# Two-lane decoder: the front of each pass made a stream of its own

**Profiler page.** One profiled execution on the slowest core, in us unless ns is written; L12 is line 12 of the kernel. 1 busy time (PEld: TensorE's weight loads), 2 busy tenths in 40 slices (PEclk: granted clock), 3 DMA queues, 4 the chain that ended last, 5 costly groups with the idle time before them and its releaser, 6 DMA issues.

```text
span 943.1 us, 17002 instructions
## 1 busy us (share of the span) xinstructions
PE 825.2 (87%) x6194; PEld 543.0 (58%) x6194; DVE 717.5 (76%) x1704; ACT 575.4 (61%) x1180; POOL 439.3 (47%) x453
## 2 busy tenths in 40 slices
PE   1699997999999978789987999898999998877998
PEld 0445564655877732467863445565677774335776
DVE  3877876987787589787778788678878757979763
ACT  0348866886657553456643879596855756444672
POOL 4346554764553225553333566456655420555420
PEclk9889998999999999899986999998999999999998
DMA  7610000000000000000000000000000000000000
GB/s 102 145 34 1 1 2 1 2 1 2 1 1 1 1 1 0 1 1 1 7 18 0 1 2 1 1 2 1 2 2 1 1 1 1 0 1 1 2 7 17
DMA packets 30733, 8.69 MB, mean 9 GB/s; under 512 B 20451, under 2 KB 30267, under 8 KB 30651
## 3 DMA queue, kind: packets, MB, share of 16 engines
q1 hardware_dynamic: 25904, 7.23, 3.7%
q10 hardware_dynamic: 4747, 0.37, 0.4%
HBM read 6.55 MB, written 1.05 MB: 8 GB/s over the span
## 4 chain that ended last, share of the span: by engine, by line
PE 50%; DVE 29%; ACT 9%; issue 7%; POOL 4%; SPq 1%; DMA 0%; DVEq 0%; POOLq 0%; ACTq 0%
PE psum L800 7%; PE psum L808 6%; PE psum L951 5%; PE psum L970 4%; DVE nmax L1524 4%; PE psum L939 4%; ACT room_p L1270 4%; DVE scratch L1704 3%; DVE sm L1699 3%; PE psum L977 3%; PE psum L821 3%; DVE wide_k L1621 2%; DVE stat L1651 2%; DVE sm L1708 2%; PE psum L785 2%
## 5 line engine op out<-in xcount | busy, mean ns | idle before, releaser
L1920 POOL TENSOR_TENSOR room_p<-room_p,rrec 128x1024 f32<-128x1024 f32 (+3 forms) x128 | 159.4, 1253 | 101.8 <-DVE rrec L1528 101.3
L1270 ACT ACTIVATE room_p<-psum,nmax 128x512 f32<-128x512 f32 x256 | 173.4, 705 | 14.5 <-DVE nmax L1524 14.3
L1524 DVE TENSOR_REDUCE nmax<-psum 128x2 f32<-128x1024 f32 x128 | 153.9, 1209 | 25.5 <-PE psum L800 25.5
L1961 POOL TENSOR_TENSOR rstd<-var_eps,minus_half 128x2 f32<-128x2 f32 x96 | 67.5, 703 | 179.4 <-DVE var_eps L1662 166.5
L1979 POOL TENSOR_TENSOR scratch<-scratch,sm 128x616 f32<-128x616 f32 x64 | 78.1, 1229 | 104.2 <-DVE sm L1710 104.2
L800 PE MATMUL psum<-wide_k,wide_q 32*128 32x512 f32 x512 | 106.8, 644 | 16.2 <-DVE scratch L1540 8.1
L808 PEld LDWEIGHTS psum<-ident,room_p 128*128 128x128 f32 x640 | 70.3, 143 | 47.1 <-issue 30.8
L808 PE MATMUL psum<-ident,room_p 128*128 128x128 f32 x640 | 86.4, 282 | 2.8 <-DVE room_p L1540 2.6
L970 PE MATMUL psum<-wide_k,wide_q 128*128 128x308 f32 x256 | 80.2, 445 | 4.6 <-ACT wide_q L1466 2.2
L1400 ACT ACTIVATE wide_v<-psum 77x1024 f32<-77x1024 f32 x64 | 64.0, 1012 | 28.8 <-PE psum L977 28.6
L977 PE MATMUL psum<-ident,scratch 128*77 128x128 f32 x512 | 68.1, 277 | 8.0 <-POOL scratch L1979 5.0
(11 more groups left out here) (259 smaller groups left out, 1686.9 us busy)
## 6 DMA issues: line engine op xcount, KB each, us to landing
x_in<-in_x_dram SPq DMA_DIRECT2D x8, 128.0 KB, 2.3
li_a<-in_L_xattn_a_li_w_dram SPq DMA_DIRECT2D x4, 256.0 KB, 4.4
out_dram<-x SPq DMA_DIRECT2D x8, 128.0 KB, 1.8
wq_a<-in_L_xattn_a_wq_dram SPq DMA_DIRECT2D x2, 256.0 KB, 3.6
wo_a<-in_L_xattn_a_li_w_dram SPq DMA_DIRECT2D x2, 256.0 KB, 4.0
wide_o<-in_L_ffn_w_dram SPq DMA_DIRECT2D x2, 256.0 KB, 4.1
moe_w<-in_L_ffn_w_dram SPq DMA_DIRECT2D x2, 256.0 KB
wk_a<-in_L_xattn_a_wk_dram SPq DMA_DIRECT2D x1, 256.0 KB, 4.9
```

The source lines that it names most:

```text
L1270: ins = A(p_ring[:, n % P_RING, g, :], ps[:, k, :], ACT.Exp, bias=nmax[b][:, n % 2, g:g + 1], accum_out=rsum[b][:, n % 2, g:g + 1])
L1524: V.tensor_reduce(nmax[b][:, n % 2, 2 * p:2 * p + 2], ps, AX_X, ALU.max, negate=True).then_inc(*by("row_max", n, p))
L1920: G.tensor_tensor(part_p, part_p, last(rrec[b][:, n % 2, 2 * p:2 * p + 2], T - (n % NT) * P), ALU.mult).then_inc(*by("p_scaled", n, p))
L1961: return G.tensor_tensor(dst, src, minus_half[0:src.shape[0], :].to_broadcast([src.shape[0], n]), ALU.pow).then_inc(*by(*tell))
```

**Starting point.**

- median of 3 runs: 947.69 us
- profiled execution: its time, its span: 944.86 us, 943.1 us
- mean granted clock of TensorE: 0.962
- TensorE busy: 825.2 us (87%)
- VectorE busy: 717.5 us (76%)
- ScalarE busy: 575.4 us (61%)
- GpSimd busy: 439.3 us (47%)
- chain that ended last: PE 50%, DVE 29%, ACT 9%, issue 7%, POOL 4%

**Computes.**

```python
# x: 4 x 512 x 128; ctx_512: 4 x 77 x 64
x = x + L0_attn(ln(x))      # shift of the sequence by half its length, matmul with W_shift, gate, norm,
                            # key/value matmuls to 64 states, scan over time, matmul back to 128
x = x + L0_xattn(ln(x), ctx_512)   # ln1; a1: self attention, 16 heads of 32, masked after the softmax, MLP;
                                   # ln2; a2: cross attention to the 77 context rows, MLP
x = x + L0_ffn(ln(x))       # 128 -> 512 -> 128, hidden rounded to a float of 4+3 bits
x = x + L1_attn(ln(x))      # gated linear attention, 16 heads of 8, 512 x 512 decay matrix
x = x + L1_xattn(ln(x), ctx_512, ctx_512)   # cross attention, 16 heads of 8
x = x + L1_ffn(ln(x))       # 8 experts of 64, top 2, dense
```

**Modification.** The front parts of half `h` go to a stream `f0` or `f1` of their own, up to the statistics of the norm ahead of self attention; that norm itself (`a1_norm`) stays in the half's stream. They get their own small statistics tiles, and their wide scratch lies in `room_p`. `carried` holds the orders that this needs: the front's first statistics in pass 1 come after self attention of both lanes in pass 0, self attention of a pass comes after the fronts of both lanes, and writing `y` (`ln1_pre`) waits for the linear attention of the pass before. `x_in` is gone: each pass has its own `x`, loaded without a wait, and only the context of pass 1 waits for that of pass 0. All values in `PLAN` and `LEAN` are others as well.

```diff
 PLAN = {
-    "a1.d.dve": 0.95, "a1.e.act": 0.57, "a1.g.0.pool": 1.35, "a1.g.1.pool": 2.03, "a1.g.2.pool": 1.09,
...
+    "a1.d.dve": 0.4, "a1.e.act": 0.65, "a1.g.0.pool": 2.27, "a1.g.1.pool": 1.21, "a1.g.2.pool": 1.26,
...
     def front(h):
-        part(h, ("in_stats", h), "dve", 1.2)
+        f = f"f{h}"
+        part(f, ("in_stats", h), "dve", 1.2)
...
-        at = chain(h, ("ln1_norm", h), at, ("dve", 1.5), ("pool", 0.7))
-        at = normed(h, "a1_norm", LN_A1, at, 0.95)
+        at = chain(f, ("ln1_norm", h), at, ("dve", 1.5), ("pool", 0.7))
+        normed(h, "a1_norm", LN_A1, at, 0.95)
...
+def carried(b, it, tag, eng):
+
+    after = []
+    if tag == ("a1", "gate"):
+        after += [(1 - b, it, ("mixed", h), "dve") for h in range(HALVES)]
+        if (b, it) == (1, 0):
+            after.append((0, 0, "prep_w", "act"))
+    if it and tag in (("in_stats", 0), ("in_stats", 1)) and eng == "dve":
+        after += [(k, it - 1, ("a1", "o", A1_STEPS - 1), "dve") for k in range(BP)]
+    if it and (tag, eng) == ("ctx_norm", "act"):
+        after.append((b, it - 1, "ck_a2", "act"))
+    if it and tag in (("ln1_pre", 0), ("ln1_pre", 1)):
+        after.append((b, it - 1, "gla_rms", "dve"))
+    return after
...
-        x_in = per_batch("x_in", [NT, D])
-        x = per_batch("x", [NT, D])
+        x = [per_batch(f"x_{it}", [NT, D]) for it in range(PASSES)]
...
+        f_stat6, f_mv = halves(per_batch("f_stat6", [NT, 6])), halves(per_batch("f_mv", [NT, 2]))
+        f_var, f_rstd = pairs_of("f_var"), pairs_of("f_rstd")
...
+        def ahead(k):
+            return [[room_p[:, (12 * b + 6 * h + k) * TH:(12 * b + 6 * h + k + 1) * TH] for h in both] for b in lanes]
+
+        f_work, f_more, f_normed = ([[tm(t) for t in of] for of in ahead(k)] for k in range(3))
+        f_fm, f_gain, f_states = ahead(3), ahead(4), ahead(5)
...
                 for h in both:
-                    if it:
-                        sp.wait_ge(*Side(b, it - 1).emptied("mixed", h))
-                    sp.dma_start(x_in_h[b][h], a["x"][n, TH * h:TH * h + TH].rearrange("(i p) d -> p i d", p=P)).then_inc(*side.loads("x_loaded", h))
...
+                    sp.dma_start(x_h[it][b][h], a["x"][n, TH * h:TH * h + TH].rearrange("(i p) d -> p i d", p=P)).then_inc(*side.loads("x_loaded", h))
+                if it:
+                    sp.wait_ge(*Side(b, it - 1).emptied("CT"))
...
+                    if n == 0 and p == 0:
+
+                        for k in lanes:
+                            for h in both:
+                                act.wait_ge(*Side(k, it).emptied("mixed", h))
```

More of the change, by code:

```diff
@@ L68 @@
[L68 to L72, removed]
@@ new lines @@
+    "gla.c.dve": 1.73, "gla.g.pe": 3.45, "gla.q.pool": 0.99, "gla.s.pe": 2.9, "gla.u.dve": 1.28,
+    "gla_exp.act": 2.07, "gla_in.act": 0.47, "gla_in.dve": 1, "gla_in.pe": 3.14, "gla_log.act": 2.01,
+    "gla_log.dve": 1.29, "gla_norm.act": 0.11, "gla_norm.dve": 0.18, "gla_norm.pe": 0.39, "gla_out.dve": 2.37,
+    "gla_out.pe": 0.42, "gla_out.pool": 1.1, "gla_ready.dve": 1.29, "gla_rms.act": 1.34, "gla_rms.dve": 1.95,
+    "gla_rms.pe": 1.21, "gla_soft.act": 1, "gla_sq.act": 0.34, "gla_sq.dve": 1.13, "gla_sq.pe": 1.78,
@@ new lines @@
+    "gla_sum.act": 1.79, "in_norm.act": 0.37, "in_norm.dve": 0.82, "in_norm.pe": 0.17, "in_stats.dve": 0.78,
+    "in_stats.pool": 1.16, "keys_a2.pool": 2.59, "keys_xa.pool": 4.59, "ln1_norm.dve": 2.57,
+    "ln1_norm.pool": 1.09, "ln1_pre.dve": 0.24, "ln2_norm.dve": 1.8, "ln2_norm.pool": 0.74,
+    "ln2_pre.dve": 0.39, "mix_kv.act": 0.84, "mix_kv.pe": 2.36, "mix_norm.act": 0.38, "mix_norm.dve": 0.78,
+    "mix_norm.pe": 0.28, "mix_scan.dve": 1.05, "mixed.dve": 1.33, "mixed.pe": 0.33, "mixed.pool": 0.56,
@@ new lines @@
+    "moe_gates.dve": 1.26, "moe_gates_fm.act": 0.21, "moe_gates_fm.pe": 0.11, "moe_hid.act": 1.35,
+    "moe_hid.pe": 1.43, "moe_mix.dve": 0.57, "moe_mix.pe": 1.51, "moe_norm.act": 0.45, "moe_norm.dve": 1.04,
+    "moe_norm.pe": 0.11, "moe_out.dve": 0.27, "moe_out.pe": 4.93, "moe_rnorm.pool": 0.91,
+    "moe_route.pe": 0.53, "moe_top.act": 0.04, "moe_top.dve": 1.3, "prep.act": 0.06, "prep.dve": 0.81,
+    "prep.pool": 4.23, "prep_c.dve": 0.31, "prep_w.act": 1.82, "prep_w.pe": 0.64, "shift.dve": 2.15,
@@ L86 @@
+    "shift.pe": 0.31, "shift.pool": 0.63, "ungated.pool": 0.96, "xa.e.act": 1.67, "xa.m.dve": 2,
+    "xa.o.act": 0.59, "xa.p.pool": 1.23, "xa.r.dve": 1.62, "xa.s.pe": 1.61, "xa.t.pe": 1.7, "xa.v.pe": 0.75,
+    "xa.x.act": 0.47, "xa_norm.act": 0.43, "xa_norm.dve": 0.53, "xa_norm.pe": 0.09, "xa_out.dve": 1.87,
+    "xa_out.pe": 1.88, "xa_out.pool": 1.09, "xa_q.act": 0.65, "xa_q.pe": 1.45, "y_a1.pool": 1.04,
+    "y_a2.pool": 0.84, "y_b1.pool": 0.51, "y_b2.pool": 1.18, "y_xa.pool": 0.71,
 }
 LEAN = {
[13 rows of a table removed]
@@ new lines @@
+    "ffn_norm.pe": -0.33, "gla.c.dve": -0.72, "gla.g.pe": 0.53, "gla.q.pool": 0.14, "gla.s.pe": 0.7,
+    "gla.u.dve": 0.74, "gla_exp.act": -0.09, "gla_in.act": -1, "gla_in.dve": 0.75, "gla_in.pe": 0.29,
+    "gla_log.act": 1, "gla_log.dve": -0.04, "gla_norm.act": 0.19, "gla_norm.dve": -0.71, "gla_norm.pe": 0.04,
+    "gla_out.dve": 0.44, "gla_out.pe": -0.24, "gla_out.pool": 0.49, "gla_ready.dve": -0.32,
+    "gla_rms.act": -0.03, "gla_rms.dve": 0.74, "gla_rms.pe": 0.74, "gla_soft.act": 0.7, "gla_sq.act": 1,
@@ new lines @@
+    "gla_sq.dve": -0.84, "gla_sq.pe": 0.48, "gla_sum.act": 0.35, "in_norm.act": -0.98, "in_norm.dve": -0.81,
+    "in_norm.pe": -0.89, "in_stats.dve": 0.25, "in_stats.pool": 0.14, "keys_a2.pool": 0.07,
+    "keys_xa.pool": -0.46, "ln1_norm.dve": 0.12, "ln1_norm.pool": -0.95, "ln1_pre.dve": -0.2,
+    "ln2_norm.dve": -0.77, "ln2_norm.pool": -0.36, "ln2_pre.dve": 0.17, "mix_kv.act": -0.94,
+    "mix_kv.pe": -0.48, "mix_norm.act": 0.79, "mix_norm.dve": -0.1, "mix_norm.pe": 0.12, "mix_scan.dve": 0.75,
@@ new lines @@
+    "mixed.dve": 0.44, "mixed.pe": -0.37, "mixed.pool": 0.92, "moe_gates.dve": 0.1, "moe_gates_fm.act": 0.52,
+    "moe_gates_fm.pe": -0.6, "moe_hid.act": 0.17, "moe_hid.pe": -0.54, "moe_mix.dve": -0.87,
+    "moe_mix.pe": 0.61, "moe_norm.act": -0.7, "moe_norm.dve": -0.94, "moe_norm.pe": -0.17,
+    "moe_out.dve": -0.03, "moe_out.pe": 0.42, "moe_rnorm.pool": 0.25, "moe_route.pe": 0.79,
+    "moe_top.act": 0.41, "moe_top.dve": 0.86, "prep.act": 0.36, "prep.dve": -0.68, "prep.pool": 0.32,
+    "prep_c.dve": -0.79, "prep_w.act": -0.12, "prep_w.pe": -0.28, "shift.dve": 0.84, "shift.pe": -0.53,
@@ L126 @@
+    "shift.pool": 0.77, "ungated.pool": 0.5, "xa.e.act": -0.24, "xa.m.dve": 1, "xa.o.act": -0.81,
+    "xa.p.pool": 0.89, "xa.r.dve": -0.3, "xa.s.pe": -1, "xa.t.pe": -0.56, "xa.v.pe": -0.33, "xa.x.act": -0.48,
+    "xa_norm.act": 0.53, "xa_norm.dve": -0.01, "xa_norm.pe": 0.12, "xa_out.dve": -0.03, "xa_out.pe": 1,
+    "xa_out.pool": 0.31, "xa_q.act": 0.16, "xa_q.pe": 0.37, "y_a1.pool": -0.39, "y_a2.pool": 0.56,
+    "y_b1.pool": -0.42, "y_b2.pool": 0.89, "y_xa.pool": 0.63,
 }
@@ L171, in front @@
         if h == 0:
-            part(h, "ctx_stats", "dve", 0.7)
-        at = part(h, ("in_stats", h), "pool", 1.03, (("in_stats", h), "dve"))
+            part(f, "ctx_stats", "dve", 0.7)
+        at = part(f, ("in_stats", h), "pool", 0.7, (("in_stats", h), "dve"))
         if h == 0:
-            part(h, "ctx_stats", "pool", 0.5, ("ctx_stats", "dve"))
-        at = normed(h, "in_norm", LN_IN, at, 0.4)
+            part(f, "ctx_stats", "pool", 0.5, ("ctx_stats", "dve"))
+        normed(h, "in_norm", LN_IN, at, 0.4, f)
@@ L189, in front @@
-        at = chain(h, ("mixed", h), (("mix_scan", h), "dve"), ("pe", 0.5, ("one", "mixed", h)), ("dve", 1.3), ("pool", 1.03))
-        part(h, ("ln1_pre", h), "dve", 0.5, (("mixed", h), "dve"))
-        at = chain(h, ("ln1_norm", h), at, ("dve", 1.5), ("pool", 0.7))
-        at = normed(h, "a1_norm", LN_A1, at, 0.95)
+            chain(f, "ctx_norm", ("ctx_stats", "pool"), ("dve", 0.2), ("pe", 0.15, ("one", "CT")), ("act", 0.5))
+        part(f, ("ungated", h), "pool", 0.7, (("in_norm", h), "dve"))
@@ new lines, in front @@
+        part(f, ("shift", h), "pe", 0.5, (("in_norm", 1 - h), "act"), opens=[(("one", "shift", h), (("shift", h), "dve"))])
+        part(f, ("shift", h), "dve", 1.25, (("shift", h), "pe"), (("ungated", h), "pool"))
+        at = part(f, ("shift", h), "pool", 0.7, (("shift", h), "dve"))
+        part(f, ("mix_norm", h), "dve", 0.62, at)
+        part(f, ("mix_norm", h), "pe", 0.25, (("mix_norm", h), "dve"), opens=[(("one", "T", LN_SHIFT, h), (("mix_norm", h), "act"))])
+        at = part(f, ("mix_norm", h), "act", 0.48, (("mix_norm", h), "pe"), (("shift", 1 - h), "pe"))
@@ new lines, in front @@
+        part(f, ("mix_kv", h), "pe", 0.9, at, opens=[(("one", "kv", h), (("mix_scan", h), "dve"))])
+        part(f, ("mix_kv", h), "act", 0.85, (("mix_kv", h), "pe"))
+        part(f, ("mix_scan", h), "dve", 1.2, (("mix_kv", h), "act"), *([(("mix_scan", 0), "dve")] if h else []))
```

(272 more changed lines are left out.)

165 lines of the change are left out of this document (21 added, 144 removed), and 50 rows, old and new, of tables (LEAN, PLAN).

**Forecast.** TensorE was taken to bound the kernel nearly everywhere, busy 825.2 of 943.1 us. Emptying the hole between passes and a higher clock gave near 19 us gross, 18 net: 947.7 - 18 = 930 us, range 916 to 943 (8 in 10).

**After the run.** New time over old: 1.0331, so slower.

The changed kernel takes 981.76 us (980.07 to 982.25), against 947.05 us for the kernel before in the same comparison: ratio 1.0331, 95% interval 1.0267 to 1.0395. It is 34.7 us slower; 18 us faster was forecast. The profiled execution spans 980.5 us at a mean granted clock of 0.932, against 943.1 us at 0.962.

A forecast was written before the change was run, and what follows sets the result against it.

The forecast's parts named there:

- the sum: Whole kernel: gross gain near 19 us, some 3 us paid, a few us regained at the end of pass 0; net 18 us.
- The strongest rival that was written down: Both passes: fronts and new order delay VectorE's cross attention and linear attention, TensorE loses some 25 us; 955 us, slower 0.06.
- The clock also stays up: Start of pass 1: key matmuls and first eight projections run at the higher clock, projections 5.49 to about 3.2; about 2 us back.
- The fronts leave the hole between the passes: From 489.3 to 509.6 us, 20.3 us: fronts leave this stretch; only attention's norm, transpose and copy stay, some 3 us.
- The fronts go to the stretch from 360 to 420 us: Front matmuls, some 7.5 us at higher clock, move where TensorE has 12 us idle; part hidden, some 3 us paid.

**Why the prediction was wrong.**

**The main cause: the new scheduling tables put nearly all expert parts of both lanes in one block at the end of each pass, and there TensorE's clock falls to half although the engine is full.** In the kernel after, TensorE is busy 24.8 of 25 us in the first block at a granted clock of 0.63, and 33.9 of 35 us in the second at 0.56; long stretches of both are at 0.50, 1.2 GHz. Two expert matmuls use only 8 of the array's rows (spreading the gates, adding the bias). With operands of 128 rows in their place (the gates thus left out of the experts' sum) and no instruction moved, the changed kernel took 948.0 us instead of 981.8, and the two blocks shrank from 24.0 and 34.4 us to 14.1 and 18.5. The same edit took only 12.9 us off the kernel before, where such parts mostly stand between other work at full clock. The difference, 33.8 - 12.9 = 21 us, is by the medians the larger part of the 34.7 us; with the interval of the 12.9 us it is 14 to 25. That the block comes from the tables and not from the streams is shown twice: the old code with the new tables (and one order in the preparation tied) took 1001.2 us, and with only the new entries for linear attention, last cross attention and experts 982.5 us, with its last block at 0.56 too.

The profiled executions, cut at two places that all these kernels have, show where the time goes (us):

| | start to first projection of pass 1 | to first matmul of its linear attention | to the end |
|---|---|---|---|
| kernel before | 509.6 | 266.3 | 167.2 |
| kernel after | 520.5 | 281.5 | 178.5 |
| before, 128-row operands | 505.0 | 267.8 | 161.9 |
| after, 128-row operands | 512.5 | 279.8 | 161.7 |

```profile
775.92 2.81 PE L879 MATMUL psum<-scratch,gla_w 128*128 128x512 f32 x6 [0.63 <-issue]
```
```profile
801.98 1.88 PE L901 MATMUL psum<-scratch,gla_w 128*128 128x512 f32 x4
```

The last part has the block of pass 1 and no fronts. The changed kernel is 11.3 us longer there, and not at all with 128-row operands. The middle part has no fronts either, in any of them, and stays 12 us longer in the changed kernel with 128-row operands (15.2 us without). The last execution of the table was some 8 us longer than the median of its kernel, so this difference may be a few us smaller. About 5 us of it is expert work that the new order puts behind the first projections (1.99 + 0.48 + 1.16 + 0.48 + 1.16 us from 528.81 us on in the kernel after). So this share belongs to the new order and not to the low clock in the block.

The Trainium skill, "TensorE: Matmul & The Clock Gate", part 1, says that a monitor sets the clock by how busy the engine has been recently. The busy share of the profile's rows does not bear that out as it reads: before the second fall, from 880 to 942 us, TensorE was busy 57.5 of 62 us at 1.00, and it stayed full through the fall. What changed was the kind of matmul, and what was multiplied. Here the measurement decides.

Point by point:

- *The new values of the tables got no term in the sum.* This is the step that failed. New values reorder every engine; on the old code they cost 53.1 us (1001.2 - 948.1), and they made the block above. The strongest rival that was written down did name the new order, but by delays of VectorE and at 955 us, and slower by over 1% had a chance of 0.06.
- *The clock also stays up.* This step failed with it. The forecast gave 2 us back in the first eight projections, which gained 0.7 (4.75 us against 5.49; the next eight take 3.60 us once the clock is back, and not the 3.2 of the forecast). The block ahead of them lost 9 us (24.8 x 0.37) in a stretch where the engine hardly paused. The forecast counted a low clock only as the follower of idle time. The kernel before had the warning in its last 4 us, at the end of a run of nothing but expert work, where the same eight expert matmuls take 2.08 us instead of 1.16:

```profile
938.22 2.08 PE L1116 MATMUL psum<-moe_w,wide_q 128*128 128x128 f32 x8
```

- *The fronts leave the hole between the passes, for 18 us net.* The mechanism is right: the hole of 20.3 us from the last expert matmul to the first projection is gone. With the new tables in both, the new streams are worth 1001.2 - 981.8 = 19.4 us. That this is near 18 is luck, as neither the gain nor the price has the size that was forecast. Of these two kernels (profiled spans 1001.6 and 980.5 us) the one with the new streams starts its first expert block 20.1 us later: that is what the fronts ahead of it cost, as far as these two traces show it. From there to the first projection it needs 24.0 us instead of 58.1, as in the old code the fronts stretch the block too, and it gains 7.2 us more behind, where the old code still has the last of its fronts. The starts of the block, old code with new tables and then the kernel after:

```profile
476.31 2.85 PE L1108 MATMUL psum<-scratch,expert_rows 8*128 8x256 f32 x12
```
```profile
496.43 3.12 PE L1150 MATMUL psum<-scratch,expert_rows 8*128 8x256 f32 x12
```

- *The fronts go to the stretch from 360 to 420 us, partly hidden, and some 3 us are paid.* Wrong in place and size. The front's matmuls of pass 1 stand from 258 to 328 us in the kernel after, between self attention and the linear attention of pass 0, where TensorE had only 4.2 us idle in the kernel before. That window before the change, and the first and the last of the front's matmuls after it:

```profile
260.00:330.00 70.00, 65.80 (x532) 52.12 (x531) 48.36 (x132) 45.04 (x78) 26.14 (x31) 1.00 0.00 1
```
```profile
257.95 0.61 PE L959 MATMUL psum<-WshT,room_p 128*128 128x128 f32 x4
326.97 0.71 PE L959 MATMUL psum<-WoT,room_p 64*128 64x128 f32 x4
```

  Of the 20.1 us paid, 10.8 are there by the first matmul of the linear attention (338.69 us against 349.49). Only the fronts' last part, on VectorE, waits for the linear attention and meets its end. VectorE's timeline there, and TensorE's wait behind it:

```profile
405.65 1.64 DVE L1694 TENSOR_TENSOR scratch<-wide_o,y 128x512 f32<-128x512 f32 x1
407.32 3.04 DVE L1729 SCALAR_TENSOR_TENSOR y<-x,f_mv,rows 128x128 f32<-128x128 f32 x4
410.28 0.60 DVE L1737 SCALAR_TENSOR_TENSOR y<-y,f_rstd,rows 128x128 f32<-128x128 f32 x2
...
416.00 0.60 DVE L1723 TENSOR_SCALAR scratch<-x,mv,rstd 128x128 f32<-128x128 f32 x2
```
```profile
408.65 1.08 PE L940 MATMUL psum<-wide_q,head_blocks 128*128 128x512 f32 x2
416.65 0.69 PE L994 MATMUL psum<-ident,scratch 128*128 128x128 f32 x2 [6.92 <-DVE scratch L1723]
```

The `f_` rows and `y` are the next pass's front; the norm of this pass that TensorE waits for (L1723) comes only after them. TensorE stands 6.92 us, and the clock is 0.66 from 410 to 430 us. No run isolated this hole, so its share of the price is argued and not shown.

What stays open: why the changed kernel is some 12 us longer than the kernel before when both have the 128-row operands (948.0 and 936.6 us), most of it between the projections and the linear attention of pass 1; whether the rows or the values of the operands keep the clock up; and which part of the tables makes the block and could be undone with the rest kept. Old entries for last attention and experts in the kernel after gave 1022.9 us, with 29 us more idle time, so the block was not removed cleanly by an order, only made harmless by other operands.

**What to carry to other kernels.**

A change that comes with a new order of everything is two changes; price the order as one, by asking which kinds of work it brings side by side, and test it on the old code. Here work that filled TensorE's time but few of its rows was cheap between full matmuls and dear in a block: look at the granted clock of every stretch, the full ones too. When work is moved off a hole, find from the orders where it will stand, and price it by how full the engines are there.

**What the runs showed that had not been expected.**

- The granted clock fell to 0.50 (1.2 GHz) with TensorE busy nearly all the time, in stretches made of matmuls on 8 rows and 128-row ones of few columns: in the kernel after it was 1.00 from 480 to 490 us, then 0.94, 0.67 and 0.50 in the next three stretches of 10 us, with 9.6, 10.0 and 9.8 us busy. It came back when the projections began (0.86 from 520 to 530 us, 1.00 from 530). With 128-row operands in the same places it did not fall.
- A matmul on 8 rows takes no less time than one on 128 of the same columns, and a little more at full clock: a bias pair with its eight expert matmuls repeats after 1.50 us (532.64 to 534.14 in the kernel after) with 8-row operands, and after 1.11 us (465.96 to 467.07 in the kernel before with that edit) with 128-row ones. Two passes, two lanes, two halves and two token tiles make 16 such sets, so about 6 of the 12.9 us that the 128-row operands saved in the kernel before. Why the 8-row form is slower was not tested. The rows of the 8-row form:

```profile
532.64 0.48 PE L1156 MATMUL psum<-moe_b,scratch 8*128 8x128 f32 x2
533.05 1.16 PE L1158 MATMUL psum<-moe_w,wide_q 128*128 128x128 f32 x8
534.14 0.48 PE L1156 MATMUL psum<-moe_b,scratch 8*128 8x128 f32 x2
```

- Tables for a static order did not carry over: with the old tables the new code took 1087.5 us, 106 us more than with its own.
